# A transformer block's kernel: the token transform in two halves of the batches, and the key projections of the first two batches in other places of the program

### Which function is being tuned?

```python
# x: (8, 256, 128), ctx: (8, 64, 128), float32
def block(x, ctx):
    # 1. autocorrelation attention against the context
    q = layernorm(x) @ Wq + bq                # 16 heads of 8
    k, v = ctx @ Wk + bk, ctx @ Wv + bv       # padded from 64 to 256 positions
    qf, kf = rfft(q over time), rfft(k over time)
    c = qf.real * kf.real - 1j * qf.imag * kf.imag
    mean_corr = irfft(c).mean(over heads and channels)      # (8, 256)
    weights, delay = top_k(mean_corr, 11)
    x = x + (sum_k softmax(weights)[k] * v[(t + delay[k]) % 256]) @ Wo + bo
    # 2. on x' = layernorm(x): latent attention with rotary q and k, causal, 16 heads of 8
    h = rmsnorm(x')
    q = rope(h @ Wq.T)
    latent = layernorm(h @ Wdkv.T)            # 64 wide
    k, v = rope(latent @ Wuk.T), latent @ Wuv.T
    x2 = x' + softmax(causal(q @ k.T / sqrt(8))) @ v @ Wo.T
    # 3. top-1 mixture of 4 experts, 128 -> 512 -> 128
    return x + x2 + expert[argmax(gate(rmsnorm(x2)))](rmsnorm(x2))
```

### Which lines change?

The transform of the tokens is made in two halves of 256 columns each, of batches 0 to 3 and 4 to 7, with eight products of TensorE for each half; the first half waits for the first 8 normalized tiles, the second for all 16. VectorE's multiplications and reductions follow the halves, and its two small copies to `kb` stand between them. In the second stage the keys of batch 0 are projected ahead of the latents of batch 1, and the keys of batch 1 ahead of the first row maxima instead of behind the first of them, with the rotation and the splitting on VectorE and ScalarE moved likewise. The keep-warm products there go from three in a row to two single ones, one ahead of batch 1's keys and one behind them (`WARM_MAXIMA` from 3 to 1, used twice). ScalarE's scaling and normalizing of batch 2 moves from unit 2 to unit 6 of step -1.

```diff
--- before.py
+++ after.py
@@ -22,7 +22,7 @@
 LN_EPS, RMS_EPS = 1e-5, 1e-6
 TOPK = 11
 WARM = 8
-WARM_MAXIMA = 3
+WARM_MAXIMA = 1
 WARM_FINISH = 2
 WARM_EXPERTS = 6
 GAIN = 64.0
@@ -496,9 +496,10 @@
             latent_back(act, 1)
             high_half(act, 0, 1, k_sum, k_hi)
             stack(act, 0, 1, 2, 4)
+            latent_turned(act, 1)
+            high_half(act, 1, 0, q_sum, q_hi)
             values_back(act, 0, 0)
-            high_half(act, 1, 0, q_sum, q_hi)
-            latent_turned(act, 1)
+            high_half(act, 1, 1, k_sum, k_hi)
             normed(act, 1)
             for i, par in steps(-1, B):
                 for u in range(UNITS):
@@ -537,13 +538,11 @@
                         latent_back(act, i + 2)
                     if u == 2 and has(i) and has(i + 1):
                         values_back(act, i + 1, 1 - par)
-                    if u == 2 and has(i + 3):
+                    if u == 2 and has(i) and has(i + 3):
                         scaled(act, i + 3)
                         normed(act, i + 3)
                     if u == 3 and has(i) and has(i + 2):
                         high_half(act, i + 2, 0, q_sum, q_hi)
-                    if falls(i, u, -1, 3):
-                        high_half(act, 1, 1, k_sum, k_hi)
                     if u == 4 and has(i) and has(i + 2):
                         latent_turned(act, i + 2)
                     if u == 5 and has(i) and has(i + 2):
@@ -551,6 +550,9 @@
                     if u == 6 and has(i + 1):
                         negate(act, i + 1, 0)
                         m_row(act, i + 1, 0)
+                    if falls(i, u, -1, 6):
+                        scaled(act, 2)
+                        normed(act, 2)
                     if u == (7 if has(i) else 1) and has(i - 1):
                         b = i - 1
                         act.wait_ge(x2_ok, b + 1)
@@ -938,17 +940,21 @@
                               start=True, stop=True).then_inc(kdft_pe, 1)
 
             pe.wait_ge(fx_in, 16)
-            for par in range(2):
-                for f in range(2):
+            for half in range(2):
+                pe.wait_ge(xn_ok, NT // 2 * (half + 1))
+                for n in range(4):
+                    par, f = n // 2, n % 2
+                    if half == 1:
+                        pe.wait_ge(kdft_sb, n + 1)
                     for h in range(TT):
-                        pe.wait_ge(xn_ok, NT)
-                        ins = pe.matmul(PS[:, 2 * par + f, :].rearrange("p (a b) -> p a b", b=P),
+                        ins = pe.matmul(PS[:, 4 * half + n, 0:2 * P].rearrange("p (a b) -> p a b", b=P),
                                         fx[:, h, P * f:P * f + P],
-                                        XN[:].rearrange("p (a c h) d -> p c h a d", c=2, h=2)[:, par, h],
+                                        XN[:].rearrange("p (a c h) d -> p c h a d", c=2, h=2)[
+                                            :, par, h, 2 * half:2 * half + 2],
                                         start=(h == 0), stop=(h == TT - 1))
                     ins.then_inc(xdft_pe, 1)
 
-            pe.wait_ge(cross_ok, 4)
+            pe.wait_ge(cross_ok, 8)
             pe.wait_ge(kqv_sb, PAIRS + 2)
             pe.wait_ge(iv_in, 16)
             pe.matmul(PS[0:B, 4, 0:T], cross[:, 0].rearrange("p a b -> p (a b)"), iv[:, 0, :], start=True, stop=False)
@@ -956,7 +962,7 @@
             pe.matmul(PS[0:B, 4, 0:T], kb[:].rearrange("p a b -> p (a b)"), flat[:], start=False,
                       stop=True).then_inc(mean_pe, 1)
 
-            pe.wait_ge(prod_ok, 4)
+            pe.wait_ge(prod_ok, 8)
 
             keep_warm(WARM)
             pe.wait_ge(ids, 4)
@@ -989,12 +995,15 @@
             queries(pe, 0)
             features(pe, 1)
             turn_latents(pe, 0)
+            keys(pe, 0)
             latents(pe, 1)
-            keys(pe, 0)
             values(pe, 0)
             pe.wait_ge(x1_ok, 4)
             queries(pe, 1)
             turn_latents(pe, 1)
+            keep_warm(WARM_MAXIMA, 3)
+            pe.wait_ge(latT_sb, 2)
+            keys(pe, 1)
             keep_warm(WARM_MAXIMA, 3)
             for i, par in steps(-1, B):
                 for u in range(UNITS):
@@ -1027,12 +1036,8 @@
                         pe.matmul(PS[:, 0, 0:E], onesb[:], cum[:], start=True, stop=True).then_inc(sums_pe, 1)
                         keep_warm(WARM_FINISH)
                         finish(pe, i - 1)
-                    if falls(i, u, -1, 2):
-                        pe.wait_ge(latT_sb, 2)
                     if u >= 2 and has(i + 1):
                         maxima(pe, i + 1, 1 - par, u - 2)
-                    if falls(i, u, -1, 2):
-                        keys(pe, 1)
                     if u == 0 and has(i) and has(i + 2):
                         features(pe, i + 2)
                     if u == 1 and has(i) and has(i + 2):
@@ -1238,18 +1243,25 @@
             norm(dve, 3)
             dve.wait_ge(kqv_sb, PAIRS)
             dve.wait_ge(consts, 3)
+            def transformed(half, n):
+
+                of, pairs = slice(2 * P * half, 2 * P * half + 2 * P), slice(2 * half, 2 * half + 2)
+                dve.wait_ge(xdft_pe, 4 * half + n + 1)
+                dve.wait_ge(kdft_sb, n + 1)
+                dve.tensor_tensor(prod[:, n, of], PS[:, 4 * half + n, 0:2 * P], kd[:, n, of], ALU.mult).then_inc(
+                    prod_ok, 1)
+                dve.wait_ge(prod_ok, 4 * half + n + 1)
+                dve.tensor_reduce(cross[:, n % 2, pairs, n // 2:n // 2 + 1],
+                                  prod[:, n, of].rearrange("p (a b) -> p a b", b=P), AX_X, ALU.add).then_inc(cross_ok, 1)
+
+            for n in range(4):
+                transformed(0, n)
             for par in range(2):
 
                 part = slice(S * par, S * par + S)
                 dve.tensor_copy(kb[part, :, par:par + 1], kqv[part, :, P:P + 1]).then_inc(kqv_sb, 1)
             for n in range(4):
-
-                dve.wait_ge(xdft_pe, n + 1)
-                dve.wait_ge(kdft_sb, n + 1)
-                dve.tensor_tensor(prod[:, n, :], PS[:, n, :], kd[:, n, :], ALU.mult).then_inc(prod_ok, 1)
-                dve.wait_ge(prod_ok, n + 1)
-                dve.tensor_reduce(cross[:, n % 2, :, n // 2:n // 2 + 1], prod[:, n, :].rearrange("p (a b) -> p a b", b=P),
-                                  AX_X, ALU.add).then_inc(cross_ok, 1)
+                transformed(1, n)
 
             dve.wait_ge(w2_in, 16)
             dve.tensor_scalar(w2[:, WQ:WDKV + L], w2[:, WQ:WDKV + L], w2[:, N1:N1 + 1], None,
@@ -1302,20 +1314,18 @@
             latent_normed(dve, 0)
             rotate(dve, 0, q_bank(0), q_pe, q_tmp, q_sum)
             low_half(dve, 0, 0, q_hi, q_ok)
+            rotate(dve, 0, k_bank(0), k_pe, k_tmp, k_sum)
             latent_stats(dve, 1)
-            rotate(dve, 0, k_bank(0), k_pe, k_tmp, k_sum)
+            low_half(dve, 0, 1, k_hi, k_ok)
             latent_normed(dve, 1)
-            low_half(dve, 0, 1, k_hi, k_ok)
             rotate(dve, 1, q_bank(1), q_pe, q_tmp, q_sum)
             low_half(dve, 1, 0, q_hi, q_ok)
+            rotate(dve, 1, k_bank(1), k_pe, k_tmp, k_sum)
+            low_half(dve, 1, 1, k_hi, k_ok)
             dve.wait_ge(w4_ok, 3 + E + 1)
             dve.wait_ge(x1_ok, 4)
             for i, par in steps(-1, B):
                 for u in range(UNITS):
-                    if falls(i, u, -1, 3):
-                        rotate(dve, 1, k_bank(1), k_pe, k_tmp, k_sum)
-                    if falls(i, u, -1, 4):
-                        low_half(dve, 1, 1, k_hi, k_ok)
                     if u == 4 and has(i) and has(i + 2):
                         low_half(dve, i + 2, 0, q_hi, q_ok)
                     if u == 6 and has(i) and has(i + 2):
@@ -1341,7 +1351,7 @@
                             normalize(dve, i - 1, c)
                     if u == 0 and has(i + 3):
                         token_stats(dve, i + 3)
-                    if u == 1 and has(i + 3):
+                    if u == (1 if has(i) else 5) and has(i + 3):
                         token_biases(dve, i + 3)
                     if u == 2 and has(i) and has(i + 2):
                         latent_stats(dve, i + 2)
```

### What does the profiler show before the change?

How to read it: one execution, slowest core, us unless ns; L and a number is a source line. 1 busy time by engine, 2 the same in 40 slices (tenths; PEclk the granted TensorE clock), 3 DMA queues, 4 the chain that set the end, 5 groups by cost and what they waited for, 6 DMA issues and landing times. The chain is left out here.

```text
span 333.9 us, 6204 instructions
## 1 busy us (share of the span) xinstructions
PE 276.3 (83%) x1899; PEld 196.4 (59%) x1914; DVE 208.1 (62%) x547; ACT 121.9 (37%) x290; POOL 165.7 (50%) x341
## 2 busy tenths in 40 slices
PE   1648966967998998898799789989998984899893
PEld 1413464623766666676576566757666852499882
DVE  3867534574464974973974886695774675266551
ACT  1022105233435546446335435335435421243330
POOL 8588513123335327328327625625528365157665
PEclk9989976585899999999889979999999996999999
DMA  8910050211011011011012011001000015233320
GB/s 265 383 45 1 2 112 0 59 40 29 2 32 35 0 40 27 2 40 57 3 32 66 0 29 36 34 22 45 33 2 32 3 50 218 79 106 93 92 65 18
DMA packets 19167, 18.59 MB, mean 56 GB/s; under 512 B 2736, under 2 KB 16560, under 8 KB 19008
## 3 DMA queue, kind: packets, MB, share of 16 engines
q1 hardware_dynamic: 15504, 10.16, 10.9%
q10 hardware_dynamic: 2256, 4.90, 4.1%
q0 software_dynamic: 1376, 3.16, 2.8%
HBM read 8.77 MB, written 5.34 MB: 42 GB/s over the span
## 5 line engine op out<-in xcount | busy, mean ns | idle before, releaser
L626 POOL TENSOR_SCALAR_AFFINE_SELECT arena<-arena 128x256 f32<-128x256 f32 x128 | 52.5, 435 | 101.3 <-ACT arena L509 101.2
L788 PE MATMUL PS<-arena,vst 128*128 128x256 f32 x256 | 83.0, 407 | 2.5 <-POOL arena L626 2.5
L509 ACT ACTIVATE arena<-PS 128x768 f32<-128x768 f32 x64 | 51.8, 809 | 59.2 <-PE PS L774 59.0
L1168 DVE TENSOR_REDUCE mx<-PS 128x4 f32<-128x1024 f32 (+1 forms) x48 | 58.6, 1222 | 23.5 <-PE PS L809 22.6
L790 PEld LDWEIGHTS PS<-arena,vst 128*128 128x128 f32 x256 | 50.4, 197 | 7.4
L790 PE MATMUL PS<-arena,vst 128*128 128x128 f32 x256 | 50.6, 280 | 0.0
L788 PEld LDWEIGHTS PS<-arena,vst 128*128 128x128 f32 x256 | 40.5, 197 | 10.0 <-issue 5.0
L1154 DVE RECIPROCAL iv<-avs 64x128 f32<-64x128 f32 x32 | 30.1, 944 | 16.0 <-ACT avs L528 14.3
L1081 PE MATMUL PS<-second,vst 128*128 x152 | 31.7, 296 | 0.0
L744 POOL DMA_INDIRECT out<-vst,where x19 | 18.8, 991 | 14.4 <-DVE vst L1435 10.0
L774 PE MATMUL PS<-qs,ks 33*128 33x256 f16 (+1 forms) x256 | 22.2, 253 | 0.9 <-DMA qs<-mneg 0.9
(11 more groups left out here) (195 smaller groups left out, 465.2 us busy)
## 6 DMA issues: line engine op xcount, KB each, us to landing
vst<-sorted_rows SPq DMA_DIRECT2D x19, 128.5 KB, 2.0
qs<-parts SPq DMA_DIRECT2D x64, 32.0 KB
ks<-parts SPq DMA_DIRECT2D x60, 32.0 KB
sorted_rows<-blank SPq DMA_DIRECT2D x4, 385.5 KB, 3.8
w<-pack ACTq DMA_DIRECT2D x1, 1040.5 KB, 9.5
X<-x SPq DMA_DIRECT2D x4, 256.0 KB, 8.5
second<-pack ACTq DMA_DIRECT2D x4, 256.0 KB, 10.5
w<-pack ACTq DMA_DIRECT2D x1, 674.0 KB, 7.3
```

Source lines behind the costliest of these rows:

```text
L509: act.activation(probs[:, u % RING, :].rearrange("p (j c) -> p j c", j=2), EX[u % 2], ACT.Exp, scale=SCALE).then_inc(exp_ok, 1)
L626: pool.affine_select(out=blocks, in_=blocks, compare_op=ALU.is_ge, fill=0.0, base=0, pattern=[[0, 2], [1, P]], channel_multiplier=-1).then ...
L788: pe.matmul(out, vst[:, par, 0, h, :], probs[:, u % RING, (T + P) * j:(T + P) * j + T], start=(h % 8 == 0), stop=False, skip_group_check=True)
L1168: dve.tensor_reduce(mx[:, par, of_tile, 2 * slot:2 * slot + 2 * heads].rearrange("p (m j) -> p m j", j=2), max_banks(b, v).rearrange("p j ...
```

### What were the times without the change?

| | before |
|---|---|
| median time of 3 runs | 338.72 us |
| time of the profiled execution | 335.98 us |
| its span, first to last instruction | 333.9 us |
| TensorE matmuls busy | 276.3 us (83%) |
| VectorE busy | 208.1 us (62%) |
| ScalarE busy | 121.9 us (37%) |
| GpSimd busy | 165.7 us (50%) |
| mean granted TensorE clock | 0.926 |
| granted clock, 20 to 25 / 25 to 30 us | 0.69 / 0.97 |
| granted clock, 65 to 70 / 70 to 75 / 75 to 80 us | 0.87 / 0.81 / 0.50 |
| VectorE busy in 70 to 75 us | 4.93 of 5.00 us |
| the two copies to `kb` on VectorE, at 22.16 us | 0.85 us |

### What did the forecast say?

VectorE was taken to bound the first stage once split and the maxima, TensorE the later loop. Terms of -2.3, -1.2 and +0.2 us summed to -3.3 us: 335.4 us, range 334.2 to 337.2.

### Faster or slower?

Run time went down by 0.62%.

The changed kernel took 335.9 us, the median of 11 runs (334.04 to 337.49), against 337.96 us for the kernel before in 11 runs (335.8 to 339.08): a ratio of 0.9938 with a 95% interval of 0.991 to 0.9965, about 2.1 us less. Measured once more, beside other runs of the kernel before, the ratio was 0.9948 (0.9915 to 0.9981).

What follows compares the result with a forecast made beforehand.

Steps and rivals of the forecast that it cites:

- keys' term: Row maxima: batch 1's rotation and splitting done while DMAs fly, so three reductions in a row end sooner; -1.2 us.
- The split's term: First stage: the first half's transform fits TensorE's idle time, so the inverse transform starts near 30.1 us, not 32.43; -2.3 us.
- A chain, so it carries on: Selection, trip through DRAM and first residual follow the inverse transform as a chain, so its -2.3 us carries on.
- the later loop shifts as it is: The later loop, bound by TensorE, was claimed to shift as it is; no separate size was given.
- batch 0's earlier keys give nothing: Second stage: batch 0's keys ready about a microsecond earlier, but 8 query DMAs stand ahead on SyncE; gives nothing.
- The allowance for the clock: Maxima: fewer warming products may leave the clock at 1.2 GHz earlier; +0.2 us.
- The rival: Maxima and batch 0's attention start: without third warming product, 1.2 GHz some 8 us more, near 339.5 us; slower chance 0.04.

### Why was the prediction right, and where its sum was not?

The forecast of 335.4 us and its range, 334.2 to 337.2, held the median of 335.9 us. The direction was right and the place too, the split of the token transform, but the sum was put together from terms that were each off, and that it still landed is in part luck: it forecast a saving of 3.3 us and 2.1 were measured, and it started from 338.72 us, the median of three runs, where eleven runs gave 337.96. A split that carried more than priced, a loss that wasn't priced, and a keys' term that didn't come alone made up a time inside the range.

**The split's term, -2.3 us at the inverse transform, was too small.** The trace shows 3.2 us (29.25 instead of 32.43 us); VectorE's sixteen operations and two copies took 7.0 us from 22.19 us where 7.8 were priced. And there are executions in which TensorE keeps 1.2 GHz for longer in the old transform: in two other traces with it the inverse began at 33.94 and 34.04 us, while all eight traces with the split had it between 29.23 and 30.00. There the split would give 4 us and more, by traces of different executions.

**"A chain, so it carries on" was the step that failed, and with it "the later loop shifts as it is".** The main cause of the measured outcome is that the split makes TensorE's work end earlier but leaves it idle, and its clock falls. In the profiled execution TensorE waited 3.21 us ahead of the inverse transform, ran it at 1.2 GHz and gave back 1.27 us at once (2.77 us instead of 1.50 to VectorE's copy). At the first residual (45.83 against 46.83 us) 1.0 us was left, and at batch 0's first scores nothing (78.42 us in both): in between the kernel before had 2.4 GHz from 56 to 59 and from 67 to 73 us, the changed one 1.2 GHz throughout. Why the clock came back in the one and not in the other, no run shows; in a second profiled execution the changed kernel had 2.4 GHz from 63 to 69 us and kept a lead of 2.8 us up to the first scores (75.60), of which 1.2 were left at the first step of the experts' table, behind the attention loop (280.37 against 281.54 us). With the split alone the kernel took as long as before (1.000, 0.9966 to 1.0034). With warming products in the two stretches in which TensorE is idle, after the transform and in the wait for the circulant matrices, the split took 334.78 us, while the kernel before with the same products in the second stretch took 339.39 us beside it. So with both stretches filled the split is worth about 4 us, and the measured 2.1 us of the whole change are what was left where they stay empty. The mean granted clocks of all executions point the same way: a median of 0.921 for the kernel before, 0.915 for the split alone, 0.917 and 0.916 for the changed kernel, 0.931 for the split with both stretches filled. From 0.921 to 0.915 is, as an estimate, 4 us more at 1.2 GHz in a span of 335 us (0.006 x 335 / 0.5). A higher clock alone is no gain, though: the kernel before with the second stretch filled had 0.927 and was no faster; in its trace the circulant products came 7.25 us behind the sending of the weights instead of 6.33, straight behind the inserted ones. Filling the first stretch alone gave the split 0.4% (0.9958, 0.9921 to 0.9996), and the whole change 335.35 us (0.989, 0.9852 to 0.9927, against 0.9938 and 0.9948 without), so by the middle values the loss isn't in one place; the intervals overlap.

One page of the Trainium skill bears on this: "TensorE: Matmul & The Clock Gate", in "What's actually happening", states that the window by which the clock gate judges TensorE is free-running and doesn't start anew with a kernel. By that the same program can meet the gate at another point in each execution. The traces agree in that the same changed program had its first scores at 78.42 and at 75.60 us, and a product of the keys' transform at about 17 us took 0.59 us in the one and 1.06 in the other; that a shifted window is the reason, no run here shows.

Two smaller changes lie on the same chain. VectorE's last step of the selection, `soft`, took 1.07 us instead of 0.47: it now runs while GpSimd makes `w1l` (33.02 to 37.99 us), and before it came just after that; all eight traces with the split have 1.07, all three without it 0.47. In the profiled execution this cost next to nothing, as a copy ahead of it took 0.26 us instead of 0.76: from the copy of the mean to the sending of the weights it was 4.98 us against 4.91. And the matrices took 6.65 us from the sending of the weights to the first product instead of 6.33.

**The keys' term, -1.2 us, was wrong; the part gives nothing alone** (1.0004, 0.9978 to 1.0031). The prediction took it that batch 1's rotation and splitting would be done while batch 0's DMAs fly. They aren't: ScalarE issues four of these DMAs before it can turn batch 1's latents (64.38 us; the issuing took from 60.96 to 64.33 us), so the keys' splitting on VectorE ends at 69.30 us, with batch 2's statistics after it until 69.91, while the DMAs had landed by about 67.5 us (without the keep-warm product behind batch 1's keys the first maxima waited for them until 67.56). With that product in place TensorE itself started the maxima only at 69.06 us, and the first reduction waited the last 0.34 us for them. It starts at 70.25 us in the changed kernel, at 69.27 before; the three reductions take 4.1 us instead of 5.0 and end at the same time (74.37 and 74.28 us). That batch 0's earlier keys give nothing, because SyncE's query DMAs stand ahead of theirs, was as predicted: these DMAs were issued from 62.73 us, 0.9 us earlier than before, and the query DMAs, which weren't touched, were 0.9 us earlier as well.

**The allowance for the clock, +0.2 us, looked at the wrong place.** It priced the missing warming product ahead of the maxima. Without the other one too the time was not lower or higher than the changed kernel's by more than the intervals (0.9955 against 0.9938 and 0.9948). The trace has the losses elsewhere: in the idle stretches around 27 and 42 us, and in the clock's return in batch 0's attention: the execution whose scores were 2.8 us earlier got its clock back 2.8 us later (89.6 instead of 86.8 us), and was only 0.7 us ahead at the first step of the experts' table, behind the attention loop.

**The rival**, that the missing third warming product would leave the maxima and the start of the attention at 1.2 GHz for 8 us more and bring the time to 339.5 us, did not come true as a whole. The profiled execution did have a clock of 0.50 from 43 to 86 us, and the maxima in it; but it began 20 us ahead of the place of the warming products, and the second profiled execution had its first maxima at 2.4 GHz with the same two products. What the low clock had taken by the first scores was the gain, and no more.

What stays open: alone the two parts gave 1.000 and 1.0004, together 0.9938 and 0.9948. The intervals of the split alone and of the whole nearly meet or overlap a little, so part of this may be spread. What the keys' part adds beside the split is therefore not shown. What was tried of it, batch 2's biases behind the first reductions, gave the split 0.9986 (0.9955 to 1.0017), about a quarter of the difference by the middle values. And that the clock is the cause rests on the kernels with inserted products and on the pace in the traces; no run could hold the clock itself.

### What carries over to other kernels?

Work that is pulled forward on TensorE leaves a hole behind it, and the hole can cost the next stage its clock: when an earlier start is worked out, find what TensorE does with the time between, and try to fill that with products into a free bank, few enough that they end before the next stage is due. Here that paid in the stretch after the split transform together with the wait for the matrices, and did not pay in that wait alone, where the circulant products came 0.9 us later behind the sending than without them. Where single executions differ by 3 us, two traces can't weigh a change of 2 us; use the trace for the mechanism and medians for the size. A part that is moved ahead "while the DMAs fly" must be followed through every engine's queue, DMA issues included, before it is called free.

### What did the runs show of the hardware that was not expected?

- The column of the granted clock can read 1.00 while TensorE is at the slow pace. In the trace of the keys' part alone it reads 1.00 from 14 to 36 us, while weight loads of 128x128 took 0.34 us up to 27 us and 0.19 from 28.4 us. The duration of a known load is the surer sign.
- The clock's return is not a fixed time behind the work's start: with first scores at 75.60, 78.42, 78.57 and 79.55 us it came back at about 89.6, 86.8, 88.1 and 89.5 us.
- VectorE's scaling of `w2` (128x320, float32) took 0.38 us where GpSimd's scaling of `w3` was over, and 1.78 us where it ran at the same time (28.74 to 30.72 us). In the first profiled execution it hid behind the slow inverse transform; in the second, whose inverse transform kept 2.4 GHz and ended at 31.01 us, VectorE came to the copy of the mean 0.2 us after that (31.21 us).
- The end of the kernel, from the experts' table on, took 52.4 us in the profiled execution of before and 54.0 us after, with the same code. The chain of each has waits for output DMAs of up to 4 us, at other places (3.98 us at 310.33 us before, 3.86 us at 300.70 us after); that they make the difference is not shown.
